# Expert rows of a Mamba-plus-mixture layer: turned by VectorE in 32x32 squares instead of by TensorE

### What is the reference?

```python
logits = jnp.einsum('nc,ec->ne', xt, gate_w)             # 4096 tokens, 8 experts
top_vals, top_idx = jax.lax.top_k(logits, 2)
top_w = jax.nn.softmax(top_vals, axis=-1)
route = zeros((N, 8)).at[arange(N)[:, None], top_idx].set(top_w)
h1 = jnp.einsum('nc,ehc->enh', xt, w1)                   # hidden size 341
h2 = jnp.einsum('nc,ehc->enh', xt, w2)
expert_out = jnp.einsum('enh,ech->enc', silu(h1) * h2, w3)
out = jnp.einsum('ne,enc->nc', route, expert_out)
x = x + mamba(xn) + out
```

### What was edited?

The 128x128 rows of a block are loaded as sixteen squares of 32x32, the square (m, j) at the place (j, m), by four DMAs for four blocks at once. VectorE's transpose turns every square in place, which gives the transpose of the whole; it writes straight to the operand of the matmuls. TensorE's transpose and ScalarE's copy are gone. There are two buffers of four blocks instead of eight of one; a load waits until the four blocks that lay in its buffer have been turned, and no longer for the puts. Gates and token numbers of all blocks are loaded apart, by two DMAs. GpSimd loads the waits of its puts by four instead of by one.

```diff
+    PUTS = 4
+    S32 = 32
+    SUB = P // S32
+    G4 = 4
...
+        meta = sb("meta", [P, LIST, 2])
...
-        xin = [carve([ROW]) for _ in range(R8)]
+        xin = [carve([G4 * SUB, S32]) for _ in range(R8 // G4)]
...
+        sorted_g = sorted_rows.rearrange("(n p) r -> n p r", p=G4 * P)
...
 # SyncE
-            def load_block(g, w):
-                if from_(g, 1):
-                    sp.wait_ge(m_out[w], 16 * (g + 1))
-                j = R8 * g + w
-                sp.dma_start(xin[w], sorted_v[j]).then_inc(m_in[w], 16)
-            for w in range(R8):
-                load_block(0, w)
+            def load_meta(lo, hi, done):
+                sp.dma_start(meta[:, lo:hi, :], sorted_v[lo:hi].rearrange("n p r -> p n r")[:, :, D:ROW]).then_inc(done, 16)
+            def load_blocks(g, w):
+                if from_(g, 1):
+                    sp.wait_ge(m_xg, R8 * (g - 1) + G4 * (w + 1))
+                src = sorted_g[R8 // G4 * g + w]
+                for j in range(SUB):
+                    sp.dma_start(xin[w][S32 * j:S32 * j + S32],
+                                 src[:, S32 * j:S32 * j + S32].rearrange("(m r) c -> r m c", r=S32)).then_inc(m_in[w], 16)
+            load_blocks(0, 0)
+            load_meta(0, R8, m_first)
+            load_blocks(0, 1)
+            load_meta(R8, LIST, m_meta)
             write_rows(QUADS - 2)
             write_rows(QUADS - 1)
-            rolled(sp, BLOCKS, R8, 0, R8, load_block, done=R8)
+            rolled(sp, LIST // G4, R8 // G4, 0, R8 // G4, load_blocks, done=R8 // G4)
...
 # GpSimd, in put(j)
+                if j % PUTS == 1:
+                    _, before_[:] = nc.values_load_multi_w_load_instructions(
+                        put_wait[0:1, j:min(j + PUTS, BLOCKS)], engines=[mybir.EngineType.Pool],
+                        min_val=16, max_val=16 * (LIST // R8 + 1))
                 if j >= 1:
-                    before_ = gp.value_load(put_wait[0:1, j:j + 1], min_val=16, max_val=16 * (LIST // R8 + 1))
                     gp.wait_ge(m_out[(j - 2) % R8], landed(j - 2))
-                    gp.wait_ge(m_out[(j - 1) % R8], before_)
+                    gp.wait_ge(m_out[(j - 1) % R8], before_[(j - 1) % PUTS])
                 gp.wait_ge(m_yo, j + 1)
-                gp.wait_ge(m_in[w], 16 * (g + 1))
...
 # ScalarE, in moe(g, w)
-                if before(j + 1, BLOCKS):
-                    evac_rows(j + 1, w + 1)
...
-                    act.activation(yo[o], bank[3][:, 0:D], ACT.Copy, scale=xin[o][:, D:D + 1]).then_inc(m_yo, 1)
+                    act.activation(yo[o], bank[3][:, 0:D], ACT.Copy, scale=meta[:, bass.ds(j - 1, 1), 0]).then_inc(m_yo, 1)
...
 # VectorE
+            def turn_rows(g, w):
+                j = R8 * g + w
+                ve_.wait_ge(m_in[w // G4], 16 * SUB * (g + 1))
+                if from_(j, 2):
+                    ve_.wait_ge(m_h2, j - 1)
+                k = SUB * (w % G4)
+                ve_.transpose(xg[w % 2], xin[w // G4][:, k:k + SUB, :].rearrange("p i c -> p (i c)")).then_inc(m_xg, 1)
             def moe(g, w):
                 j = R8 * g + w
                 if before(j, BLOCKS):
                     fetch(g, w)
                 if from_(j, 1):
                     activate(g, w)
+                if before(j + 1, BLOCKS):
+                    turn_rows(g if w < R8 - 1 else g + 1, (w + 1) % R8)
                 if before(j, BLOCKS):
                     fetch_w3(g, w)
...
 # TensorE
-            def turn_rows(g, w):
-                ...
-                pe.transpose(bank[2][:, 0:P], xin[w][:, 0:D], ident[:, :]).then_inc(m_T, 1)
...
-                    if before(j + 1, BLOCKS):
-                        turn_rows(g if w < R8 - 1 else g + 1, (w + 1) % R8)
```

More of the change, by code:

```diff
@@ L281, in build @@
         c_in = sems("c_copied", 2)
-        m_in = sems("block_in", R8)
-        m_T, m_h1, m_h2, m_o = (sem(n) for n in ("rows_transposed", "h1_ready", "h2_ready", "expert_out_ready"))
+        m_in = sems("blocks_in", R8 // G4)
+        m_first, m_meta = sem("first_block_meta_in"), sem("block_meta_in")
+        m_h1, m_h2, m_o = (sem(n) for n in ("h1_ready", "h2_ready", "expert_out_ready"))
         m_w, m_w3, m_xg, m_s, m_a, m_yo = (sem(n) for n in ("w1_w2_copied", "w3_copied", "rowsT_ready", "silu_ready", "act_ready",
@@ L514, in _ @@
             bound = gp.to_reg(N - 1)
+            before_ = []
             def put(j):
                 g, w = j // R8, j % R8
+                if j % PUTS == 1:
+                    _, before_[:] = nc.values_load_multi_w_load_instructions(
+                        put_wait[0:1, j:min(j + PUTS, BLOCKS)], engines=[mybir.EngineType.Pool],
+                        min_val=16, max_val=16 * (LIST // R8 + 1))
                 if j >= 1:
-                    before_ = gp.value_load(put_wait[0:1, j:j + 1], min_val=16, max_val=16 * (LIST // R8 + 1))
                     gp.wait_ge(m_out[(j - 2) % R8], landed(j - 2))
-                    gp.wait_ge(m_out[(j - 1) % R8], before_)
+                    gp.wait_ge(m_out[(j - 1) % R8], before_[(j - 1) % PUTS])
                 gp.wait_ge(m_yo, j + 1)
-                gp.wait_ge(m_in[w], 16 * (g + 1))
+                if j == 0:
+                    gp.wait_ge(m_first, 16)
+                elif j == R8:
+                    gp.wait_ge(m_meta, 16)
                 gp.indirect_dma_start(
-                    out=token_rows, out_offset=bass.IndirectOffsetOnAxis(ap=xin[w][:, D + 1:D + 2].bitcast(U32), axis=0),
+                    out=token_rows, out_offset=bass.IndirectOffsetOnAxis(ap=meta[:, j, 1:2].bitcast(U32), axis=0),
                     in_=yo[w], in_offset=None, bounds_check=bound, oob_is_err=False,
@@ L694, in _ @@
             rolled(act, QUADS + 1, 4, 1, 2, scan, done=1)
[L697 to L704, removed]
+            act.wait_ge(m_first, 16)
             def moe(g, w):
@@ L718, in moe @@
                     act.wait_ge(m_o, j)
+                    if fixed(j) and j == R8 + 1:
+                        act.wait_ge(m_meta, 16)
                     if from_(j, R8 + 1):
                         act.wait_ge(m_out[o], 16 * (g + 1 if w >= 1 else g))
-                    act.activation(yo[o], bank[3][:, 0:D], ACT.Copy, scale=xin[o][:, D:D + 1]).then_inc(m_yo, 1)
+                    act.activation(yo[o], bank[3][:, 0:D], ACT.Copy, scale=meta[:, bass.ds(j - 1, 1), 0]).then_inc(m_yo, 1)
             moe(0, 0)
@@ L1071, in _ @@
             fetch(0, 1)
+            turn_rows(0, 0)
+            turn_rows(0, 1)
             gate(QUADS - 1, 1)
             activate(0, 1)
+            turn_rows(0, 2)
             fetch_w3(0, 1)
@@ L1229, in scan @@
                         pe.wait_ge(v_bw, q + 1)
-                    else:
-                        pe.wait_ge(m_xg, 3)
                     for m in range(Q):
@@ L1294, in _ @@
             pe.wait_ge(s_z, HEADS * QUADS)
-            turn_rows(0, 0)
             def hidden(to, x, weights):
```

### What did one profiled run look like?

How to read it: one execution, slowest core, us unless ns; L and a number is a source line. 1 busy time by engine, 2 the same in 40 slices (tenths; PEclk the granted TensorE clock), 3 DMA queues, 4 the chain that set the end, 5 groups by cost and what they waited for, 6 DMA issues and landing times. The chain is left out here.

```text
span 350.5 us, 8086 instructions
## 1 busy us (share of the span) xinstructions
PE 306.2 (87%) x2360; PEld 251.9 (72%) x2360; DVE 253.8 (72%) x588; ACT 182.0 (52%) x451; POOL 225.5 (64%) x204
## 2 busy tenths in 40 slices
PE   0686886989999999998979898999999999999970
PEld 0442322566776767866868898999999999999970
DVE  7918992499999999999774565766676666766630
ACT  2764578755857568575133444444444444444430
POOL 7760734760767677676701776768686868688684
PEclk9999899699999999999989999999999999999995
DMA  7999110421414235052231344434343444445340
GB/s 223 255 380 406 57 36 23 114 64 43 102 50 138 54 110 123 33 135 74 64 92 33 38 63 55 63 52 68 51 68 47 68 61 54 64 53 68 50 45 3
DMA packets 44646, 31.37 MB, mean 90 GB/s; under 512 B 6629, under 2 KB 41293, under 8 KB 44621
## 3 DMA queue, kind: packets, MB, share of 16 engines
q0 software_dynamic: 13568, 13.26, 20.4%
q1 hardware_dynamic: 28877, 16.77, 18.4%
q10 hardware_dynamic: 2176, 1.05, 1.1%
HBM read 13.59 MB, written 15.84 MB: 84 GB/s over the span
## 5 line engine op out<-in xcount | busy, mean ns | idle before, releaser
L525 POOL DMA_INDIRECT out<-work x71 | 116.1, 1636 | 41.5 <-issue 19.9
L1299 PE MATMUL bank<-work 128*128 128x128 f32 x852 | 117.1, 278 | 1.2 <-DVE work L923 0.8
L1299 PEld LDWEIGHTS bank<-work 128*128 128x128 f32 x852 | 108.2, 195 | 1.8 <-DVE work L923 1.0
L494 POOL DMA_INDIRECT sorted_rows<-rows,dest x64 | 68.9, 1076 | 24.0 <-issue 18.4
L1324 PE MATMUL bank<-xnT,work 128*128 128x128 f32 x426 | 59.3, 275 | 0.5 <-ACT work L721 0.5
L1053 DVE TENSOR_TENSOR work<-bank,work 128x384 f32<-128x384 f32 x71 | 39.5, 556 | 25.4 <-PE bank L1299 24.7
L721 ACT ACTIVATE work<-bank,work 128x128 f32<-128x128 f32 x71 | 26.1, 367 | 60.0 <-PE bank L1324 60.0
L1324 PEld LDWEIGHTS bank<-xnT,work 128*128 128x128 f32 x426 | 53.4, 192 | 0.7 <-issue 0.7
L803 DVE SCALAR_TENSOR_TENSOR work<-work,w_conv 128x512 f32<-128x512 f32 x72 | 52.4, 768 | 0.7
L1035 DVE COPY work<-w_exp 128x682 f32 x71 | 38.9, 548 | 15.5 <-issue 15.1
L713 ACT ACTIVATE work<-bank 128x384 f32<-128x384 f32 x71 | 34.8, 490 | 23.5 <-PE bank L1299 23.5
(11 more groups left out here) (156 smaller groups left out, 418.0 us busy)
## 6 DMA issues: line engine op xcount, KB each, us to landing
sorted_rows<-work POOLq DMA_DIRECT2D x9, 520.0 KB, 10.2
work<-sorted_rows SPq DMA_DIRECT2D x71, 65.0 KB, 1.9
work<-ecum_rows SPq DMA_DIRECT2D x16, 128.0 KB, 3.4
work<-work SPq DMA_DIRECT2D x16, 128.0 KB, 2.6
out<-acc SPq DMA_DIRECT2D x16, 128.0 KB, 2.7
w_exp<-in_w1T SPq DMA_DIRECT2D x1, 1364.0 KB
w_exp<-in_w2T SPq DMA_DIRECT2D x1, 1364.0 KB
out<-work POOLq DMA_INDIRECT x71, 3.3
```

The costliest lines, as they stand in the source:

```text
L494: gp.indirect_dma_start(out=sorted_rows, out_offset=bass.IndirectOffsetOnAxis(ap=dest[:, s, r:r + 1], axis=0), in_=rows[:, r, :], in_offse ...
L525: gp.indirect_dma_start(out=token_rows, out_offset=bass.IndirectOffsetOnAxis(ap=xin[w][:, D + 1:D + 2].bitcast(U32), axis=0), in_=yo[w], i ...
L1299: t = pe.matmul(to[:, P * k:P * k + P], weights[:, P * k:P * k + P], x, start=True, stop=True)
```

### How long did it take before?

| what | value |
|---|---|
| median of 3 runs | 352.1 us (351.46 to 352.44) |
| the profiled execution's own time | 352.26 us |
| its span in the trace | 350.5 us |
| mean granted TensorE clock | 0.97 of full speed |
| TensorE matmul busy | 306.2 us, 87% |
| VectorE busy | 253.8 us, 72% |
| GpSimd busy | 225.5 us, 64% |
| ScalarE busy | 182.0 us, 52% |

### Faster or slower?

The kernel now needs 2.7% more time.

The changed kernel takes 362.17 us (median of 4 runs, 361.0 to 363.22), the kernel before 352.27 us (351.46 to 352.95) beside it. The ratio is 1.0273 with a 95% interval of 1.0232 to 1.0314: slower by 9.9 us, where 346 us had been forecast. The profiled execution took 363.22 us, its span is 361.4 us.

What follows compares the result with a forecast made beforehand. The prediction took TensorE to bound the expert stretch at 2.16 us a block; 0.11 us less over 71 blocks is 8 us, counted as about 7 us because the first blocks overlap the scan, giving 346 us, range 341 to 362 us.

Steps and rivals of the forecast that it cites:

- Fewer register loads should take 0.1 us or more off a put: GpSimd's puts, 1.64 us each plus 0.53 us idle, 0.28 us of it issue: fewer register loads save 0.1 us or more.
- GpSimd stays just under TensorE: Expert stretch: GpSimd's 1.64 us a put plus 0.53 us idle, less 0.1 us or more, stays just under TensorE.
- TensorE's 2.05 us: Expert blocks: the time a block that no other engine may exceed if TensorE's gain is to hold.
- TensorE's gain: Expert blocks: dropping the transpose removes one matmul record in 19, 0.11 us of 2.16 us a block, about 7 us counted.
- the estimate of 0.25 us and the bound of 0.39 us: VectorE's 128x128 turn: estimated 0.25 us, at most the 128x384 copy's 0.39 us; VectorE's sum 1.94 us, at worst 2.08 us.
- The DMA doubt: Row loads: 520-byte rows become four 128-byte pieces and a tiny one, 2,048 for four blocks; estimated 2 to 3 us a batch.
- 375 us case: Small pieces cost 36 ns or more, about 10 us a batch beside puts; loads pace the stage at 2.5 us a block.
- The 16 to 36 ns that had been reckoned: Load queue: a 128-byte piece estimated at 16 to 25 ns; the slow case takes the mean packet's full 36 ns.
- The chance of 0.30 for "slower": Whole kernel: chance 0.30 of slower, against 0.62 for faster by over 0.3% and 0.08 for within 0.3%.

### Why was the prediction wrong?

The prediction let TensorE set the pace of the expert stage, took 0.11 us a block off it, about 7 us in all, held the other engines to stay just under it, and kept its doubt for the DMA. It gave 346 us, and the kernel takes 362.2 us.

**The main cause is GpSimd's load of four registers in one go.** With the waits loaded one by one again and all else of the change kept, the kernel took 352.85 us, so without the group load 9.3 of the 9.9 us are gone. With only the load by four put into the kernel before, that went from 352.4 to 358.5 us, 6.1 us; why the two differ by 3.2 us stays open. GpSimd's sequencer, which takes its instructions in order, works on registers while the previous put runs. One value takes 0.29 us to load and some 0.2 us of checks, which is hidden behind a put of 1.6 us. Four values take 0.99 us and then four times some 0.22 us, 1.9 us in a row, and only then does the sequencer get to the waits and the issue. The chain of the changed kernel shows one such slot (POOLq is GpSimd's sequencer, L536 the load and its checks, L547 the put; the first of the four checks seems to lie in the line of 344.45):

```profile
343.46 0.98 POOLq L536
344.45 0.18 POOL out L547
344.63 0.03 issue
...
344.71 0.15 POOLq L536
...
344.93 0.15 POOLq L536
...
345.16 0.15 POOLq L536
...
345.44 0.51 issue
...
346.00 0.17 issue
346.16 0.94 POOL out L547
```

From the start of the load to the start of its put pass 2.7 us, 1.9 us of it register work. The put before had started at 343.77 us and ended at 345.33 us, so 0.83 us stood idle instead of 0.30 us. The last of the 18 loads has only two values and takes 0.52 us; the put behind it waits just the usual 0.30 us, as that much is still hidden.

The Trainium skill, "Runtime: NRT & Kernel Launch", section "Instruction fetch mechanics", puts such a TENSOR_LOAD at about 200 ns a register even in bulk, with an eye to the loads that the runtime adds to a kernel. The trace has much the same for this table in SBUF: (0.99 - 0.29) / 3 = 0.23 us for each further value. By the traces' own durations there was nothing to save by grouping: four single loads with their checks are 4 x 0.5 = 2.0 us, the group is 1.9 us.

**"Fewer register loads should take 0.1 us or more off a put" was the step that failed.** It read the 0.28 us of issue that GpSimd spent on average ahead of a put as the time of the register load. In the changed kernel 0.30 us still stay ahead of the puts before which nothing is loaded; the single load had been hidden. The step had no duration of a group load behind it, and in place of a saving the 18 group loads made their slots 7.4 us longer.

**"GpSimd stays just under TensorE" failed as well, and would have cost the gain even without the group load.** GpSimd's mean put of 1.64 us and 0.30 us between two make 1.94 us, but at the 7 changes of expert the put before must have landed, and the distance is 3.9 us. Over 70 distances that is 149.5 us, 2.14 us a block, and the kernel before already stood at 150.6 us, 2.15 us a block. The prediction compared GpSimd's 1.64 + 0.53 us with TensorE's 2.05 us and let it pass, though that is 2.17 us, and 2.07 us even with the hoped-for 0.1 us off. With single loads and rows loaded whole, TensorE's last matmul came 8.4 us sooner than in the kernel before (331.9 against 340.3 us) and the last put only 0.9 us sooner; the time was 352.28 us.

**TensorE's gain was about right, but TensorE did not set the pace alone.** A block takes it 2.02 us where nothing holds it, against 2.11 us in the kernel before when both add only half the rows by each put: 0.09 us, not 0.11 us. The forecast read 2.16 us from the profile, in which the puts already had a part; with puts of half the rows the kernel before went from 352.66 to 347.45 us. The gain ends in a queue of finished rows: in the changed kernel eight buffers fill, ScalarE waits 52.5 us for landings between 200 and 340 us, and TensorE falls back to 2.33 us a block.

**VectorE was right.** The turn measured 0.30 us, between the estimate of 0.25 us and the bound of 0.39 us, and VectorE is busy 32 of 40 us where TensorE runs freely. The Trainium skill, "VectorE: DVE Perf Modes", section "The three transpose paths", has 311 ns for 128x128 in bf16 as sixteen separate 32x32 blocks; the trace has 301 ns in float32.

**The DMA doubt named the wrong way to the slow side.** The prediction held a 375 us case against the small pieces. With the group loads kept and rows loaded in pieces of 512 bytes the kernel took 361.76 us, within the scatter the same as with 128 bytes. Splitting added 7 ns of engine time for each extra packet. The 16 to 36 ns that had been reckoned were for a whole piece, not for an extra one; worked out from the mean packet of 30 ns with whole rows, as an estimate, a piece of 128 bytes comes to (30 + 3 x 7) / 4 = 13 ns, still less. With single register loads the kernel with small pieces was 0.7% or about 2.5 us slower than with whole rows (their intervals just overlap), so the pieces may cost a little there, but nothing near 23 us. The chance of 0.30 for "slower" came true by another mechanism than the one it rested on.

### What carries over to other kernels?

Before speeding up the engine with the highest busy share, add up the slowest repeated chain that follows it, with its rare long steps: here 63 puts at 1.94 us and 7 at 3.9 us were already within 1.1 us of the measured distance from first put to last. Register work of GpSimd's sequencer was free here while it fitted under the put in flight: single loads of some 0.5 us with their checks and a load of two values left the usual 0.30 us of idle time, 1.9 us for four values made a slot 0.4 us longer on average (7.4 us over 18). Grouping the loads made one lump out of pieces that had been hidden, and each register still cost its share. Where a bracket of "issue" has the same length ahead of instructions with and without the suspected work, that work is not what it shows.

### What did the runs show of the hardware beyond what was expected?

- A load of four registers from one row of SBUF by GpSimd took 0.99 us (median, up to 1.16 us), of two 0.52 us, of one 0.29 us.
- An indirect add of 64 rows takes GpSimd 1.49 us on average, of 128 rows 1.63 us: half the rows take off only 9%.
- Splitting rows of 512 bytes into four pieces of 128 bytes cost 7 ns of DMA engine time for each extra packet. The kernel's time did not change clearly by it with the group loads (362.17 against 361.76 us), and with single loads perhaps by 0.7%, with intervals that just overlap.
